# One program block instead of two around the turn from attention to experts

**Profiler page.** The page is one execution under the profiler, slowest core; times in us unless marked ns, Lnnn a source line. Parts: engine busy times, 40 slices in busy tenths (PEclk is TensorE's granted clock), DMA queues, the critical chain, the costliest instruction groups (busy, mean ns, idle before and its releaser), DMA issues. The chain is left out here.

```text
span 939.6 us, 20643 instructions
## 1 busy us (share of the span) xinstructions
PE 844.8 (90%) x6131; PEld 760.8 (81%) x6132; DVE 535.1 (57%) x1435; ACT 355.1 (38%) x941; POOL 547.4 (58%) x508
## 2 busy tenths in 40 slices
PE   5778899999999999999863299999999999999985
PEld 4667799999999999999753299999999999999941
DVE  1455466777767777667752654555545555455426
ACT  1434466555666565665542211111211112111115
POOL 2444476657666566665663597735547367873252
PEclk9989799999999999999975599999999999999999
DMA  6213522222222222212111444224131144442136
GB/s 205 54 44 133 188 63 65 71 63 64 78 57 74 64 63 68 70 52 63 53 48 45 150 163 159 88 90 151 34 146 28 34 137 148 145 144 82 55 107 212
DMA packets 61558, 88.29 MB, mean 94 GB/s; under 512 B 19381, under 2 KB 51178, under 8 KB 60500
## 3 DMA queue, kind: packets, MB, share of 16 engines
q1 hardware_dynamic: 49056, 41.29, 15.5%
q0 software_dynamic: 10544, 45.55, 14.0%
q10 hardware_dynamic: 1924, 1.03, 0.4%
HBM read 51.34 MB, written 22.80 MB: 79 GB/s over the span
## 5 line engine op out<-in xcount | busy, mean ns | idle before, releaser
L1207 DVE CAST act_high<-L 128x512 fp32r<-128x512 f32 x86 | 53.7, 625 | 168.0 <-PE L L1297 168.0
L1057 POOL TENSOR_TENSOR w_high<-raw,nil 128x5376 fp32r<-128x5376 f32 x7 | 64.0, 9149 | 78.9 <-PE L L1275 78.9
L358 POOL TENSOR_TENSOR ot_low<-work,ot_high 128x216 fp32r<-128x216 f32 x44 | 28.2, 641 | 131.2 <-ACT ot_high L488 131.2
L1273 PE MATMUL L<-w_high,act_high 128*128 x301 | 92.0, 306 | 0.0
L787 PE MATMUL L<-work 128*128 128x128 f32 x616 | 82.7, 289 | 4.3 <-ACT xt_high L458 3.3
L347 POOL TENSOR_TENSOR work<-work 108x768 f32<-108x768 f32 x44 | 69.5, 1579 | 28.6 <-DMA work<-work 28.6
L1275 PE MATMUL L<-w_high,act_low 128*128 x301 | 85.3, 283 | 0.0
L1274 PE MATMUL L<-w_low,act_high 128*128 x301 | 85.1, 283 | 0.0
L787 PEld LDWEIGHTS L<-work 128*128 128x128 f32 x616 | 76.2, 200 | 8.9 <-ACT xt_high L458 7.1
L1059 POOL TENSOR_TENSOR w_low<-raw,w_high 128x5376 fp32r<-128x5376 f32 x7 | 82.7, 11812 | 0.6
L1129 ACT ACTIVATE sg<-Y 128x384 f32<-128x384 f32 x43 | 21.2, 492 | 148.4 <-PE Y L1275 148.4
(11 more groups left out here) (229 smaller groups left out, 2418.8 us busy)
## 6 DMA issues: line engine op xcount, KB each, us to landing
raw<-in_expert_w POOLq DMA_DIRECT2D x8, 2688.0 KB, 9.3
work<-work SPq DMA_DIRECT2D x396, 36.0 KB
work<-in_patches SPq DMA_DIRECT2D x22, 324.0 KB, 3.0
xa<-expert_rows_in SPq DMA_DIRECT2D x43, 128.0 KB, 2.1
yt<-expert_rows_out POOLq DMA_DIRECT2D x42, 128.0 KB, 2.4
raw<-token_rows_out POOLq DMA_DIRECT2D x18, 256.0 KB, 4.3
expert_rows_out<-rr SPq DMA_DIRECT2D x22, 128.0 KB
expert_rows_out<-hc SPq DMA_DIRECT2D x21, 128.0 KB, 1.7
```

What stands on the lines that cost most here:

```text
L358: P.tensor_tensor(ot_parts[l][1][:], ot[l], ot_parts[l][0][:], ALU.subtract).then_inc(ot_low[l], 1)
L1057: P.tensor_tensor(h, raw[e % RAW][:], nil[:].to_broadcast([128, EXPERT_COLS]), ALU.add).then_inc(high_part, 1)
L1207: V.tensor_copy(high, src).then_inc(high_done, 1)
L1273: T.matmul(ps, x[0], w_high, start=start, stop=False)
```

**Old kernel.**

| what | value |
|---|---|
| time, median of 3 runs | 940.93 us (938.74 to 943.82) |
| profiled execution: own time / span | 941.18 us / 939.6 us |
| busy share of the span: PE, DVE, ACT, POOL | 90%, 57%, 38%, 58% |
| PE busy and granted clock, 450 to 470 us | 16.05 of 20 us, 0.91 |
| PE busy and granted clock, 500 to 510 us | 3.48 of 10 us, 0.50 |
| PE busy and granted clock, 510 to 534 us | 0.83 of 24 us, 0.50 |
| PE busy and granted clock, 534 to 538 us | 3.75 of 4 us, 0.50 |
| PE busy and granted clock, 542 to 600 us | 58.00 of 58 us, 1.00 |
| PE busy, 600 to 900 us | 298.40 of 300 us |
| SyncE's four zero stores | first issued at 520.15 us, last done issuing at 524.13 us |
| GpSimd's share of the first weight rest (`w_low`, 1792 columns) | 524.80 us, 3.97 us long |
| zero store, issue to landing | median 3.0 us |
| tile load (`xa`), issue to landing | median 2.1 us |

**Task.**

```python
h = x_patches @ W.T + b + pos                         # 64 images x 36 patches, 256 wide
h = layernorm(h + attention_a(h))                     # 16 heads, window mask
x = h + attention_b(rmsnorm(h) * ln1_w)               # rope, causal
g = rmsnorm(x) * ln2_w
weights = top2_renormalised(softmax(g @ router_w))    # 8 experts, 2 for each of 2304 tokens
moe = sum_e weights_e * ((silu(g @ w_gate_e) * (g @ w_up_e)) @ w_down_e)   # inner width 896
h = layernorm(h + x + moe)                            # float32 throughout
```

**Modification.** Both stages lie in one block: the body of each engine of the first block becomes a function that the engine's body of the second calls first. TensorE waits for the last total of counts (`totalled`), VectorE's closing wait on `gated` is gone, and it waits for the residual stores before it writes `w_low`. ScalarE splits the first 3584 columns of expert 0, then issues the four zero stores that GpSimd issued, then splits the remaining 1792 columns; VectorE's part of the split waits for the first of these two only (`first_high`), GpSimd's for the second (`high_part`). The diff below leaves out the change of indentation.

```diff
-        with nc.Block() as block:
-            @block.sync
-            def _(sp):
+        def attention_sp(sp):
...
-            @block.gpsimd
-            def _(pool):
+        def attention_pool(pool):
...
-            @block.scalar
-            def _(act):
+        def attention_act(act):
...
-            @block.vector
-            def _(dve):
+        def attention_dve(dve):
...
                 steps(dve, body)
-                dve.wait_ge(gated, GROUPS)
 
-            @block.tensor
-            def _(pe):
+        def attention_pe(pe):
...
         with nc.Block() as block:
             @block.sync
             def _(sp):
+                attention_sp(sp)
                 zero_tails(sp, 0, zeroed)
                 sp.wait_ge(rows_ready, 1)
                 sp.wait_ge(zeroed, 16 * EXPERTS // 2)
-                sp.wait_ge(spare_zeroed, 16 * (SPARE_TILES + EXPERTS // 2))
+                sp.wait_ge(spare_zeroed, 16 * SPARE_TILES)
+                sp.wait_ge(tails_zeroed, 16 * EXPERTS // 2)
...
             @block.gpsimd
             def _(pool):
+                attention_pool(pool)
...
-                zero_tails(pool, 1, spare_zeroed)
                 pool.wait_ge(high_part, 1)
...
             @block.scalar
             def _(act):
+                attention_act(act)
                 act.wait_ge(expert_loaded[0], 16)
-                A.activation(high[:, 0:EXPERT_COLS], raw[0][:], ACT.Copy).then_inc(high_part, 1)
+                A.activation(high[:, 0:FIRST_COLS], raw[0][:, 0:FIRST_COLS], ACT.Copy).then_inc(first_high, 1)
+                zero_tails(act, 1, tails_zeroed)
+                A.activation(high[:, FIRST_COLS:EXPERT_COLS], raw[0][:, FIRST_COLS:], ACT.Copy).then_inc(high_part, 1)
...
             @block.vector
             def _(dve):
+                attention_dve(dve)
...
-                dve.wait_ge(high_part, 1)
+                dve.wait_ge(first_high, 1)
+                for i in range(2):
+                    dve.wait_ge(res_stored[i], 8 * GROUPS)
                 V.tensor_tensor(low_[:, 0:FIRST_COLS], raw[0][:, 0:FIRST_COLS], high[:, 0:FIRST_COLS], ALU.subtract)\
                  .then_inc(experts_ready, 1)
...
             @block.tensor
             def _(pe):
+                attention_pe(pe)
+                pe.wait_ge(totalled, GROUPS)
                 T.matmul(Lb[3][:, 0:EXPERTS], oneb[0:ROWS, :], totb[0:ROWS], start=True, stop=True).then_inc(counts_ready, 1)
```

More of the change, by code:

```diff
@@ L141, in program @@
         out_ready, out_stored, bank_sum = sem("out_ready"), sem("out_stored"), sem("bank_sum")
-        refined = sem("refined")
+        refined, first_high, tails_zeroed = sem("refined"), sem("first_high"), sem("tails_zeroed")
         xt_low, ot_low = ([sem(f"{n}_low{l}") for l in range(2)] for n in ("xt", "ot"))
@@ new lines, in attention_sp, with spread_v, body @@
+        def attention_sp(sp):
+            sp.dma_start(pat[0], patches[:, 0:1].rearrange("p o (t r) -> p (o t) r", r=ROWS)).then_inc(pat_loaded[0], 16)
+            sp.dma_start(tokw, tok_w).then_inc(tokw_loaded, 16)
+            sp.dma_start(pat[1], patches[:, 1:2].rearrange("p o (t r) -> p (o t) r", r=ROWS)).then_inc(pat_loaded[1], 16)
+            for dst, src in consts[0::2]:
+                sp.dma_start(dst, src).then_inc(consts_loaded, 16)
+            for dst, src in late_consts[0::2]:
+                sp.dma_start(dst, src).then_inc(late_loaded, 16)
+            def spread_v(l):
+                for h in range(3):
+                    for b in range(IPG):
+                        sp.dma_start(vrep[l][SEQ * h:SEQ * (h + 1), b],
+                                     vs[l][SEQ * b:SEQ * (b + 1)]).then_inc(AB[l]["vrep"], 16)
+            def body(s, par, step):
+                if step is None or step + 2 < GROUPS:
+                    if step is None or step >= EMBED_FIRST:
+                        sp.wait_ge(pat_low, split_count(s))
+                    else:
+                        sp.wait_ge(embedded, s + 1)
+                    sp.dma_start(pat[par], patches[:, row_of(s + 2, step)].rearrange("p o (t r) -> p (o t) r", r=ROWS))\
+                      .then_inc(pat_loaded[par], 16)
+                if live(step, 0):
+                    sp.wait_ge(AB[0]["vs"], s + 1)
+                    if past(s):
+                        sp.wait_ge(AB[0]["vx"], s)
+                    spread_v(0)
+                if live(step, 2):
+                    now, before_it = alone(sp, s - 1), alone(sp, s - 2)
+                    sp.wait_ge(AB[1]["vs"], now)
+                    if past(before_it):
+                        sp.wait_ge(AB[1]["vx"], before_it)
+                    spread_v(1)
+                if live(step, 4):
+                    sp.wait_ge(res_ready, s - 3)
+                    sp.dma_start(residual[row_of((s - 4) * ROWS, step, ROWS), :], res[par][0:ROWS]).then_inc(res_stored[par], 16)
+            steps(sp, body)
+            for i in range(2):
+                sp.wait_ge(res_stored[i], 8 * GROUPS)
@@ new lines, in attention_pool, with expand_v, low_x, low_o @@
+        def attention_pool(pool):
+            P.memset(nil[:], 0.0)
+            for l in range(2):
+                P.memset(vx[l], 0.0).then_inc(setup_pool, 1)
+                P.memset(pr[l], 0.0).then_inc(setup_pool, 1)
+                P.memset(qm[l], 0.0).then_inc(setup_pool, 1)
+            for i in range(3):
+                P.memset(xt[i], 0.0).then_inc(setup_pool, 1)
+            P.memset(zero[:, 0:DIM], 0.0).then_inc(setup_pool, 1)
+            pool.wait_ge(setup_pool, 10)
+            pool.wait_ge(consts_loaded, 16 * len(consts))
+            for l in range(2):
+                P.tensor_copy(vx[l][0:ROWS].rearrange("p b (h d) -> p b h d", d=VW)[:, :, :, HD],
+                              bc(hm3[0:ROWS], 1, [ROWS, IPG, CHUNKS * 3])).then_inc(setup_pool, 1)
+            def expand_v(l, n):
+                pool.wait_ge(AB[l]["vrep"], 144 * n)
+                if past(n - 1):
+                    pool.wait_ge(AB[l]["o"], n - 1)
+                shape = [ROWS, IPG, HEADS, HD]
+                P.tensor_tensor(vx[l][0:ROWS].rearrange("p b (h d) -> p b h d", d=VW)[:, :, 0:HEADS, 0:HD],
+                                vrep[l][0:ROWS].rearrange("p b (h d) -> p b h d", d=HD),
+                                hm3[0:ROWS, 0:HEADS].unsqueeze(1).unsqueeze(3).to_broadcast(shape),
+                                ALU.mult).then_inc(AB[l]["vx"], 1)
+            def low_x(l, n):
+                pool.wait_ge(AB[l]["xt"], 2 * n)
+                P.tensor_tensor(xt_parts[l][1][:], xt[l][:, :, 0:ROWS], xt_parts[l][0][:], ALU.subtract).then_inc(xt_low[l], 1)
+            def low_o(l, n):
+                pool.wait_ge(AB[l]["ot"], 2 * n)
+                P.tensor_tensor(ot_parts[l][1][:], ot[l], ot_parts[l][0][:], ALU.subtract).then_inc(ot_low[l], 1)
+            def body(s, par, step):
+                if live(step, 4):
+                    low_o(1, s - 3)
+                if live(step, 5):
+                    rows = last_rows(step, 5)
+                    pool.wait_ge(ranked, alone(pool, s - 4))
+                    P.tensor_tensor(totb[0:rows], totb[0:rows], cntb[0:rows], ALU.add).then_inc(totalled, 1)
+                if live(step, 3):
+                    expand_v(1, s - 2)
+                if live(step, 0):
+                    low_x(0, s + 1)
+                if live(step, 3):
+                    pool.wait_ge(AB[1]["mx"], s - 2)
+                    P.tensor_tensor(z[1][0:ROWS], z[1][0:ROWS], bc(mx[1][0:ROWS], 2, E4), ALU.subtract)\
+                     .then_inc(AB[1]["z"], 1)
+                if live(step, 2):
+                    low_x(1, s - 1)
+                if live(step, 5):
+                    rows = last_rows(step, 5)
+                    pool.wait_ge(slots_ready, alone(pool, s - 4))
+                    pool.wait_ge(gated, alone(pool, s - 4))
+                    for k in range(2):
+                        P.indirect_dma_start(xs, bass.IndirectOffsetOnAxis(slot[1 - par][0:rows, k:k + 1], 0),
+                                             h2k[k][1 - par][0:rows], None).then_inc(scattered[1 - par], 16)
+                if live(step, 2):
+                    pool.wait_ge(qk_copied, s - 1)
+                    P.tensor_tensor(qk_cos, qk_sb, cosT, ALU.mult).then_inc(by_cos, 1)
+                if live(step, 4):
+                    pool.wait_ge(rr_ready, s - 3)
+                    if past(8 * s - 32 - 8 * par):
+                        pool.wait_ge(res_stored[par], 8 * s - 32 - 8 * par)
+                    P.tensor_tensor(res[par][0:ROWS], rr[0:ROWS], hc[par][0:ROWS], ALU.add).then_inc(res_ready, 1)
+                if live(step, 1):
+                    low_o(0, s)
+                if live(step, 0):
+                    expand_v(0, s + 1)
+                if live(step, 2):
+                    pool.wait_ge(kk_ready, s - 1)
+                    P.tensor_tensor(kx[1], bc(kk[:], 1, [128, 4, ROWS]), bc(hm4b, 2, [128, 4, ROWS]),
```

(239 more changed lines are left out.)

871 lines of the change are left out of this document (303 added, 568 removed).

**Forecast.** No engine's work was taken to bound the turn, but waiting at the block-end meeting. The matmul of counts comes 8.0 us earlier, the load 7.2 us, the first expert matmul 9.5 us, giving 931.4 us, range 927.5 to 935.5 us.

**Effect.** Faster: a run takes 1.2% less time than it did.

The kernel with the change takes 930.91 us (median of 4 runs, 927.23 to 934.47) against 942.38 us: a ratio of 0.9883, 95% interval 0.9849 to 0.9917, so 11 us faster, between 8 and 14. (A fourth run of before, 944.13 us, moved its median from 940.93 to 942.38 us.) The profiled execution took 927.23 us, its span was 925.5 us.

A forecast was written before the change was run, and what follows sets the result against it.

The forecast's parts named there:

- The meeting: End of the first block: one wait replaces all engines' meeting, so the counts' matmul starts near 510.6 us, 8.0 us earlier.
- The size: Whole change: first expert matmul at 524.8 us against 534.25 us, 9.5 us earlier, and the kernel at 931.4 us.
- The gain reaches the end: From the first expert matmul on: TensorE is busy 298.40 of 300 us, so the 9.5 us arrive whole.
- The slow start of the experts: Start of the experts: the slow clock stays, as TensorE still idles some 14 us.
- The named way to no gain: Turn and loops: longer instruction streams fetch code and stall TensorE by 10 us, giving 941 us; within 0.5% had chance 0.11.
- The store chain: Zero stores before the tile load: last issued near 517.5 us, landing 3.0 us, load at 520.8 instead of 527.96 us.
- `endf`: VectorE's small instruction after the total: its 4.41 us, nearly all beside GpSimd's `w_low`, should mostly be escaped.
- the two splits: Split of expert 0: with GpSimd's part released later, VectorE's split (3.87 us before) should end near 521 us.

**Why the prediction was right.**

**The meeting.** The prediction said that the matmul of the counts would start 0.3 us behind the last total instead of 8.3 us, once a single wait stood in place of the meeting of all engines at the end of the block. It starts 0.06 us behind it. Losing the meeting is the main cause of the measured outcome: with one block alone, and the stores and the split as they were, the kernel was 10 us faster (929.18 against 938.92 us) and the turn from the last total to the first expert matmul was 14.75 us, against 23.99 us before and 14.55 us with the whole change. With the stores and the split alone the time did not move (ratio 1.0007, 0.9985 to 1.0030). The 8.3 us are two things: with one block and a wait for GpSimd's last work put back, the matmul came 3.76 us behind the total, which leaves 4.5 us for the crossing itself. Nearly all of that is GpSimd's drain at the end of the block, which lasted 4.4 us beyond its last recorded work; the exchange of semaphores took 0.2 us. The prediction had the 8 us as one lump.

**The size.** Predicted were 9.5 us off the turn and 931.4 us; the turn lost 9.44 us and the median is 930.91 us. That the total came so near is in part luck. The medians lay 11.5 us apart in the first comparison and 9.7 us in a second one of the same two kernels (929.42 against 939.08 us), the median of before was anything from 938.92 to 942.38 us, and the end of attention moves by 5 us between executions of kernels that have the same attention.

**The gain reaches the end.** TensorE was said to be so busy behind the turn that all of it would arrive. From the first expert matmul to the end it took 405.35 us before and 404.85 us after, and 404.63 to 406.36 us in six further profiles. The slow start of the experts stayed, as was said: TensorE's granted clock was 0.50 over the first 4 us from the first expert matmul on, against 0.53 before. The named way to no gain, that longer instruction streams would cost TensorE 10 us over the span, does not show: attention ended no later with one block (506.05 to 509.25 us) than with two (504.88 to 510.26 us), and the stretch behind the turn was no longer (404.85 to 406.10 us against 404.63 to 406.36 us).

**The store chain: the term was right, two of its parts were not.** The prediction let ScalarE issue its stores after the first piece of its split, the last near 7.2 us behind the total, landing in 3.0 us, and the tile load 10.5 us behind it. ScalarE's queue issued the first at 507.68 us, in the middle of the piece that ran from 505.69 to 508.86 us, and was through with the last 5.5 us behind the total; landing then took a median of 4.4 us, and why it took longer is not shown. The two errors cancel, and the load went out 10.44 us behind the total. The same sum counted the move of the stores off GpSimd as part of the gain. It is hardly any: left on GpSimd in one block, they let the load go out 10.78 us behind the total, 0.34 us later.

**`endf`.** VectorE's small instruction was to escape its 4.4 us beside GpSimd's `w_low`, and did: 0.16 us. It did so with either half of the change alone (0.26 us with one block alone, 0.16 us with the stores and the split alone), and as `endf` stood on the chain that ended last before, this is where the 1 to 1.3 us come from that the turn lost beyond the meeting. But the step that failed is what the prediction made of the two splits. It watched VectorE's part only and let GpSimd's run beside it for free. GpSimd's part began 0.7 us behind VectorE's 3.89 us and took 7.04 us instead of 3.97 us: it ended 3.82 us after VectorE's, as if it had started only then. Its end, at 520.43 us, is the last thing that the first expert matmul waited for. It cost next to nothing, only because the tile's own split was ready at 520.33 us. With one block alone GpSimd's part ended at nearly the same place, 14.4 us behind the total against 14.3 us. This is why the second half of the change bought no more than 0.2 us of the turn once the first was there: it won 0.34 us on the load's chain and 0.1 us on GpSimd's part, to which the stall had gone from VectorE.

The Trainium skill, page "SBUF — State Buffer", section "SBUF: two separate sides", describes such a stall: VectorE and GpSimd share one pair of ports under an exclusive lock, taken for a whole instruction by whichever starts first of a GpSimd instruction and a VectorE instruction in a two-port mode or, against a GpSimd instruction that reads SBUF, with two inputs in SBUF, and "the other fully blocks". By that rule GpSimd's 3.97 us begin where VectorE's end; the trace agrees: in all five kernels that had the two side by side GpSimd's part ended 3.82 to 3.83 us behind VectorE's and took 7.04 to 7.40 us. Before the change it was VectorE's `endf` that was held, though its recorded start (524.39 us) lies ahead of that of GpSimd's part (524.80 us); which of two starts first cannot be read from the recorded starts there.

**What to carry to other kernels.**

A boundary between blocks is a meeting of all engines: it costs the wait for the slowest one's last work and, here, 4.5 us on top, nearly all of it GpSimd's drain. Look at how long each engine's drain lasts beyond its last work before you price the boundary. Where the next stage needs one result only, a single wait on that result gives both back, and it was worth 1% of this kernel. Move work between engines only once the chain that ends last is known to run through it, and before splitting work between VectorE and GpSimd, look at whether the two pieces will stand in each other's way.

**What the runs showed of the hardware that was not expected.**

- At the end of the first block GpSimd's drain lasted 6.40 us, from 511.9 to 518.3 us, 4.4 us beyond its last recorded work and 3.3 us beyond the last DMA traffic (none from 515.0 us on); the drains of the others took under 0.4 us. It was 6.41 and 6.40 us in two more executions, and 0.18 us at the start of the kernel.
- ScalarE's queue issued stores while ScalarE was still at an earlier instruction: VectorE had the row numbers for them ready at 506.75 us, the first store was issued at 507.68 us, and the instruction ahead of it ended at 508.86 us. The next ScalarE instruction, behind the four stores in the queue, did not begin before they were issued (511.61 us), an idle gap of 2.75 us.
- A count raised by GpSimd's queue came some 2 us ahead of GpSimd's last work: with it the matmul of the counts started 1.69 us behind the last total, with a count that hangs on GpSimd's own instruction 3.76 us behind it.
- With VectorE subtracting out of SBUF, GpSimd's subtraction of 1792 columns took 7.04 to 7.40 us instead of 3.97 us, while VectorE's own took 3.87 to 3.89 us (3.87 us alone).
- The end of attention moved by 5.4 us (504.88 to 510.26 us) over eight executions whose attention is the same. In four of them, with the latest end among them, TensorE's clock fell to 1.2 GHz ahead of a burst of 24 matmuls, which took 3.83 us; in the three with the earliest ends (504.88 to 506.10 us) it took 2.06 us.
